# First loads of an attention layer in one queue in order of use, and the first weights split on ScalarE and VectorE

### What is the reference?

```python
q = jnp.einsum('bpd,hde->bphe', x, W_Q) + b_Q      # k and v alike
scores = jnp.einsum('bqhe,bkhe->bhqk', q, k) / ATTN_SCALE
scores = jnp.where(causal, scores, IGNORE)
attn = jax.nn.softmax(scores, axis=-1)
z = jnp.einsum('bkhe,bhqk->bqhe', v, attn)
out = jnp.einsum('bqhe,hed->bqd', z, W_O) + b_O
...
x = _layernorm(x + attention(x))
x = _layernorm(x + ffn(x))     # w1 and w2 quantised to -1, 0, 1; exact gelu
```

### What does the change do?

SyncE's queue now takes, without a wait between them: the four chunks of x's first block, the K weights, the second block of x as two halves of two chunks each, the V weights, the third and the fourth block. ScalarE's queue keeps the Q weights and the biases. The first Q and K weights are split by ScalarE (high) and VectorE (low), the V weights still by GpSimd. The second block is split in halves at positions 3.4 and 3.5, and unit q1 waits for each half by itself. TensorE's identity matmuls are 42 for 48 and wait for seven constants, not nine.

```diff
-WARM = 48
+WARM = 42
...
-    return frame(True, False, [(3.9, ("x", 1)), (8.0, ("x", 2)), (13.0, ("x", 3))])
+    return frame(True, False, [(3.4, ("x", 1)), (3.5, ("x", 2)), (8.0, ("x", 3)), (13.0, ("x", 4))])
...
+    X_PARTS = [(0, slice(c, c + 1)) for c in range(C)] + [(1, slice(0, 2)), (1, slice(2, 4)), (2, slice(0, 4)),
+                                                         (3, slice(0, 4))]
+    X_DONE = (C, C + 2, C + 3, C + 4)
...
     def sync(sp, wo_load, zt_load):
-        for c in range(C):
-            sp.dma_start(x_raw[:, 0, c, :], xT[c * P:(c + 1) * P, 0:BANK]).then_inc(x_first[c], 16)
-        for g in range(1, GROUPS):
-            blk = slice(g * BANK, (g + 1) * BANK)
-            if g == 1:
-
-                sp.wait_ge(w_loaded[1], 16)
-            sp.dma_start(x_raw[:, g, :, :], xT.rearrange("(c p) t -> p c t", p=P)[:, :, blk]
-                         ).then_inc(x_loaded[g], 16)
...
+        for n in range(C):
+            load_x(n)
+        load_w(1)
+        load_x(C)
+        load_x(C + 1)
+        load_w(2)
+        load_x(C + 2)
+        load_x(C + 3)
...
     def gpsimd(pool):
-        for n in (1, 2):
-            pool.wait_ge(w_loaded[n], 16)
-            split(first, n)
+        pool.wait_ge(w_loaded[2], 16)
+        split(first, 2)
...
     def scalar(act, wo_hi_part, zt_hi_part):
-        for c in range(C):
-            act.wait_ge(x_first[c], 16)
-            hi_part(x_hi[:, c, 0:BANK], x_raw[:, 0, c, :]).then_inc(x_hi_ready, 1)
+        def w_part_hi(n):
+            act.wait_ge(w_loaded[n], 16)
+            hi_part(w_hi[:, n, :, :], w_raw[:, n, :, :]).then_inc(w_part[n], 1)
+
+        x_part(0)
+        w_part_hi(0)
+        for n in range(1, C):
+            x_part(n)
+        w_part_hi(1)
...
     def vector(dve, wo_lo_part, zt_lo_part):
-        dve.wait_ge(w_loaded[0], 16)
-        dve.tensor_copy(w_hi[:, 0, :, :], w_raw[:, 0, :, :]).then_inc(w_part[0], 1)
-        dve.wait_ge(w_part[0], 1)
-        dve.tensor_tensor(w_lo[:, 0, :, :], w_raw[:, 0, :, :], w_hi[:, 0, :, :].bitcast(F32), ALU.subtract
-                          ).then_inc(w_ready[0], 1)
-        for c in range(C):
+        x_part(0)
+        w_part_lo(0)
+        for n in range(1, C):
+            x_part(n)
+        w_part_lo(1)
...
     def tensor(pe, fill):
-        pe.wait_ge(consts, 9)
+        pe.wait_ge(consts, 7)
         for n in range(WARM):
             nc.tensor.matmul(z_ps[:, 0:P], ident_bf[:], ident_bf[:], start=True, stop=True)
+        pe.wait_ge(consts, 9)
...
-                            pe.wait_ge(x_lo_ready, C + g if g else 1)
+                            pe.wait_ge(x_lo_ready, (1, C + 1, C + 3, C + 4)[g])
...
+                        elif col == 0 and g == 1 and c == 2:
+                            pe.wait_ge(x_lo_ready, C + 2)
```

More of the change, by code:

```diff
@@ L309, in attention_stage @@
     shift, acc, z_ps = banks[5], banks[6], banks[7]
-    x_loaded = [sem(f"x_loaded{g}") for g in range(GROUPS)]
-    x_first = [sem(f"x_first{c}") for c in range(C)]
+    X_PARTS = [(0, slice(c, c + 1)) for c in range(C)] + [(1, slice(0, 2)), (1, slice(2, 4)), (2, slice(0, 4)),
+                                                         (3, slice(0, 4))]
+    X_DONE = (C, C + 2, C + 3, C + 4)
+    x_loaded = [sem(f"x_loaded{n}") for n in range(len(X_PARTS))]
     x_hi_ready = sem("x_hi_ready")
@@ L409, in sync, with load_x, load_w @@
     def sync(sp, wo_load, zt_load):
-        for c in range(C):
-            sp.dma_start(x_raw[:, 0, c, :], xT[c * P:(c + 1) * P, 0:BANK]).then_inc(x_first[c], 16)
-        for g in range(1, GROUPS):
-            blk = slice(g * BANK, (g + 1) * BANK)
-            if g == 1:
-                sp.wait_ge(w_loaded[1], 16)
-            sp.dma_start(x_raw[:, g, :, :], xT.rearrange("(c p) t -> p c t", p=P)[:, :, blk]
-                         ).then_inc(x_loaded[g], 16)
+        x_v = xT.rearrange("(c p) t -> p c t", p=P)
+        def load_x(n):
+            g, cs = X_PARTS[n]
+            sp.dma_start(x_raw[:, g, cs, :], x_v[:, cs, g * BANK:(g + 1) * BANK]).then_inc(x_loaded[n], 16)
+        def load_w(n):
+            sp.dma_start(w_raw[:, n, :, :], w_dram[n][0, :, :].rearrange("(c p) e -> p c e", p=P)
+                         ).then_inc(w_loaded[n], 16)
+        for n in range(C):
[6 more added lines that the diff above has]
+        load_x(C + 3)
         f_v = [f.rearrange("(n p) d -> n p d", p=P) for f in (f1, f2)]
@@ L454, in run @@
                     if frame_head.reg is None and frame_head.add == 0 and n == 0:
-                        sp.wait_ge(x_lo_ready, C + GROUPS - 1)
+                        sp.wait_ge(x_lo_ready, len(X_PARTS))
                     head.wait(sp, f_summed, 2, n)
@@ L548, in hi_part, with x_part @@
             return nc.scalar.activation(out, src, ACT.Identity, bias=bias)
[L550 to L559, removed]
-        for c in range(C):
-            act.wait_ge(x_first[c], 16)
-            hi_part(x_hi[:, c, 0:BANK], x_raw[:, 0, c, :]).then_inc(x_hi_ready, 1)
+        act.dma_start(w_raw[:, 0, :, :], w_dram[0][0, :, :].rearrange("(c p) e -> p c e", p=P)
+                      ).then_inc(w_loaded[0], 16)
+        act.dma_start(b_raw[:, 0:3], bqkv[0, :, :]).then_inc(b_loaded, 16)
+        def x_part(n):
+            g, cs = X_PARTS[n]
+            act.wait_ge(x_loaded[n], 16)
+            hi_part(x_hi[:, cs, g * BANK:(g + 1) * BANK], x_raw[:, g, cs, :]).then_inc(x_hi_ready, 1)
+        def w_part_hi(n):
[6 more added lines that the diff above has]
+        w_part_hi(1)
         act.wait_ge(b_set, 3)
@@ L593, in run @@
                 elif kind == "x":
-                    x_part(n)
+                    x_part(C + n - 1)
                 elif kind == "v":
@@ L606, in run @@
                     if frame_head.reg is None and frame_head.add == 0 and slot_ring[at] >= EVEN:
-                        act.wait_ge(x_lo_ready, (slot_ring[at] - EVEN) // 4 + C)
+                        act.wait_ge(x_lo_ready, X_DONE[(slot_ring[at] - EVEN) // 4])
                     hi_part(slot(head.parity, n)[:, 0:w], score[bank_ring[at]][:, 0:w]).then_inc(copied, 1)
@@ L637, in vector, with x_part, w_part_lo @@
     def vector(dve, wo_lo_part, zt_lo_part):
-        def x_part(g):
+        def x_part(n):
+            g, cs = X_PARTS[n]
             blk = slice(g * BANK, (g + 1) * BANK)
-            dve.wait_ge(x_hi_ready, C + g)
-            dve.tensor_tensor(x_lo[:, :, blk], x_raw[:, g, :, :], x_hi[:, :, blk].bitcast(F32), ALU.subtract
+            dve.wait_ge(x_hi_ready, n + 1)
+            dve.tensor_tensor(x_lo[:, cs, blk], x_raw[:, g, cs, :], x_hi[:, cs, blk].bitcast(F32), ALU.subtract
                               ).then_inc(x_lo_ready, 1)
-        dve.wait_ge(w_loaded[0], 16)
-        dve.tensor_copy(w_hi[:, 0, :, :], w_raw[:, 0, :, :]).then_inc(w_part[0], 1)
-        dve.wait_ge(w_part[0], 1)
-        dve.tensor_tensor(w_lo[:, 0, :, :], w_raw[:, 0, :, :], w_hi[:, 0, :, :].bitcast(F32), ALU.subtract
-                          ).then_inc(w_ready[0], 1)
-        for c in range(C):
-            dve.wait_ge(x_hi_ready, c + 1)
-            dve.tensor_tensor(x_lo[:, c, 0:BANK], x_raw[:, 0, c, :], x_hi[:, c, 0:BANK].bitcast(F32), ALU.subtract
-                              ).then_inc(x_lo_ready, 1)
+        def w_part_lo(n):
+            dve.wait_ge(w_part[n], 1)
+            dve.tensor_tensor(w_lo[:, n, :, :], w_raw[:, n, :, :], w_hi[:, n, :, :].bitcast(F32), ALU.subtract
+                              ).then_inc(w_ready[n], 1)
+        x_part(0)
[3 more added lines that the diff above has]
+        w_part_lo(1)
         dve.wait_ge(b_set, 3)
@@ L786, in run @@
                         if frame_head.reg is None and frame_head.add == 0 and col == 0:
-                            pe.wait_ge(x_lo_ready, C + g if g else 1)
+                            pe.wait_ge(x_lo_ready, (1, C + 1, C + 3, C + 4)[g])
                         ring_free(pe, head, ("unit", n))
-                    if frame_head.reg is None and frame_head.add == 0 and n == 0 and c:
-                        pe.wait_ge(x_lo_ready, c + 1)
+                    if frame_head.reg is None and frame_head.add == 0:
+                        if n == 0 and c:
+                            pe.wait_ge(x_lo_ready, c + 1)
+                        elif col == 0 and g == 1 and c == 2:
+                            pe.wait_ge(x_lo_ready, C + 2)
                     nc.tensor.matmul(out[:], w_hi[:, col, c, :], x_hi[:, c, blk], start=(c == 0), stop=False)
```

### Where does the old version spend its time?

How to read it: one execution, slowest core, us unless ns; L and a number is a source line. 1 busy time by engine, 2 the same in 40 slices (tenths; PEclk the granted TensorE clock), 3 DMA queues, 4 the chain that set the end, 5 groups by cost and what they waited for, 6 DMA issues and landing times.

```text
span 1922.6 us, 33387 instructions
## 1 busy us (share of the span) xinstructions
PE 1869.7 (97%) x9138; PEld 1540.0 (80%) x9138; DVE 1576.1 (82%) x2833; ACT 1207.7 (63%) x2383; POOL 983.9 (51%) x907
## 2 busy tenths in 40 slices
PE   8999999999999999999999999999987699999998
PEld 7888888888888888888888888878875588888886
DVE  5989899999999898989989999889898566645554
ACT  4777777777777777777777777777776112222221
POOL 2556566666666666656556666666656222211110
PEclk9999999999999999999999999999998799999999
DMA  4101111111110111101111111111032555401100
GB/s 131 40 23 51 27 47 34 46 33 51 29 51 23 51 38 36 51 23 51 28 45 39 46 34 50 24 50 29 28 99 61 181 202 186 142 28 44 44 22 23
DMA packets 103047, 107.58 MB, mean 56 GB/s; under 512 B 16608, under 2 KB 73952, under 8 KB 100832
## 3 DMA queue, kind: packets, MB, share of 16 engines
q1 hardware_dynamic: 99872, 100.59, 17.7%
q0 software_dynamic: 1280, 4.20, 0.6%
q10 hardware_dynamic: 1728, 0.79, 0.1%
HBM read 80.25 MB, written 25.30 MB: 55 GB/s over the span
## 4 chain that ended last, share of the span: by engine, by line
PE 92%; DVE 4%; DMA 2%; issue 2%; ACT 1%; POOL 0%; SPq 0%; ACTq 0%; DVEq 0%; POOLq 0%
PE bank L792 9%; PE bank L794 9%; PE bank L793 9%; PE bank L858 7%; PE bank L824 6%; PE bank L825 6%; PE bank L823 6%; PE bank L860 6%; PE bank L859 6%; PE bank L1423 3%; PE bank L1424 3%; PE bank L1163 3%; PE bank L1164 3%; PE bank L1165 3%; PE bank L1407 3%; PE bank L1408 3%
## 5 line engine op out<-in xcount | busy, mean ns | idle before, releaser
L531 POOL TENSOR_TENSOR lo_odd<-p_odd,p_hi 128x512 fp32r<-128x512 f32 (+1 forms) x352 | 395.1, 1135 | 298.1 <-DVE bank L730 117.6
L531 POOL TENSOR_TENSOR lo_even<-p_even,p_hi 128x512 fp32r<-128x512 f32 (+3 forms) x288 | 326.9, 1146 | 228.4 <-ACT p_hi L547 91.4
L792 PE MATMUL bank<-x_hi,w_hi 128*128 128x512 f32 x768 | 320.5, 417 | 3.3 <-DVE x_lo L642 2.5
L700 DVE TENSOR_TENSOR top<-bank,top 128x512 f32<-128x512 f32 (+2 forms) x528 | 308.7, 585 | 10.6 <-ACT p_odd L547 5.0
L794 PE MATMUL bank<-x_hi,w_lo 128*128 128x512 f32 x768 | 302.4, 394 | 0.0
L793 PE MATMUL bank<-x_lo,w_hi 128*128 128x512 f32 x768 | 301.4, 392 | 0.0
L858 PE MATMUL bank<-p_hi,v_hi 128*128 128x512 f32 (+3 forms) x640 | 250.5, 391 | 5.4 <-ACT z_raw L547 2.4
L860 PE MATMUL bank<-p_hi,v_lo 128*128 128x512 f32 (+3 forms) x640 | 234.7, 367 | 0.0
L824 PE MATMUL bank<-q_lo,k_hi 128*128 128x512 f32 (+3 forms) x640 | 233.0, 364 | 0.0
L823 PE MATMUL bank<-q_hi,k_hi 128*128 128x512 f32 (+3 forms) x640 | 232.3, 363 | 0.6 <-DVE top L700 0.6
L825 PE MATMUL bank<-q_hi,k_lo 128*128 128x512 f32 (+3 forms) x640 | 232.8, 364 | 0.0
(11 more groups left out here) (125 smaller groups left out, 3999.9 us busy)
## 6 DMA issues: line engine op xcount, KB each, us to landing
rinv_all<-rinv_scratch SPq DMA_DIRECT2D x64, 256.0 KB, 4.0
z_scratch<-z_raw SPq DMA_DIRECT2D x64, 256.0 KB, 2.4
zt_raw<-z_scratch SPq DMA_DIRECT2D x16, 1024.0 KB, 4.8
f_raw<-in_w SPq DMA_DIRECT2D x16, 256.0 KB, 4.2
f_raw<-in_w2T SPq DMA_DIRECT2D x16, 256.0 KB, 2.6
wo_raw<-in_wo SPq DMA_DIRECT2D x8, 512.0 KB, 3.3
x_t<-in_x SPq DMA_DIRECT2D x16, 256.0 KB, 4.9
f_raw<-in_w1T SPq DMA_DIRECT2D x8, 512.0 KB, 3.1
```

The lines of the kernel that those rows point to most:

```text
L531: pool.tensor_tensor(slot(s, n, True)[:, 0:w], slot(s, n)[:, 0:w], p_hi[:, n % PRING, 0:w].bitcast(F32), ALU.subtract).then_inc(lo_done, 1)
L792: nc.tensor.matmul(out[:], w_hi[:, col, c, :], x_hi[:, c, blk], start=(c == 0), stop=False)
```

### How long did it take before?

| what | before |
|---|---|
| median of 3 runs | 1924.18 us |
| lowest, highest | 1923.65, 1924.56 us |
| the profiled execution, own time | 1924.27 us |
| its span in the profile | 1922.6 us |
| mean granted TensorE clock | 0.987 |
| TensorE busy | 1869.7 us, 97% |
| VectorE busy | 1576.1 us, 82% |
| ScalarE busy | 1207.7 us, 63% |
| GpSimd busy | 983.9 us, 51% |

### Did it help?

The edit hardly moved the run time (-0.21%).

The changed kernel takes 1919.93 us (median of 14 runs, 1919.30 to 1921.16) where the kernel before takes 1924.18 us (14 runs, 1921.98 to 1925.79): 4.25 us less, a ratio of 0.9979 with a 95% interval of 0.9971 to 0.9986. The forecast was 1919.4 us in a range of 1917.8 to 1922.2. The profiled execution has a span of 1918.2 us for 1922.6 before.

What follows compares the result with a forecast made beforehand. TensorE, busy for 97% of the span, was taken as the bound, so early losses last to the end: 0.9 + 0.8 + 2.4 + 1.7 = 5.8 us, less about 1 us, leaves 4.8 us and 1919.4 us, range 1917.8 to 1922.2.

Steps and rivals of the forecast that it cites:

- The gap between k0 and q1: Unit q1's 2.5 us wait: first half lands before 10 us, ready near 12.5 us when k0 ends; gains 2.4 us.
- The first two terms: TensorE's start: identity matmuls end near 6.8 us, 0.9 us earlier; q0's 0.83 us wait for its last chunk vanishes.
- The clock: After the gap before q1: with no gap, no drop to 0.50 from about 17.7 to 21.1 us; gains 1.7 us.
- What comes back: First score tiles wait about 1 us in all for VectorE's maxima and low parts; third block lands near 14 us.

### Why was the prediction right in its result and wrong in two of its terms?

The forecast was 1919.4 us, from four gains of 0.9, 0.8, 2.4 and 1.7 us (5.8 together) less 1 us given back; 1919.93 us was measured. TensorE's work starts with three projection units of twelve matmuls each: q0 and k0 (Q and K of the first block of x) and q1 (Q of the second block); the score tiles follow.

**The main cause.** In the kernel before, TensorE stood idle for 2.5 us between k0 and q1, waiting for the second block of x as one piece, and then ran for 3.4 us at the lower clock. With the block in halves q1 starts 2.60 us earlier (14.51 for 17.11 us), and the clock stays at its upper level, which brings another 1.69 us by the first score tile (17.26 for 21.55 us). Of these 4.29 us, 0.8 are lost again by the sixth score tile, and the 3.5 us that are left are carried, within 0.15 us, to 1226 us. With everything of the change kept but the second block loaded and split as one whole, the kernel took 1923.35 us, against 1924.16 of the kernel before, and was 0.13 us ahead of it at 61 us: the halves are what the gain hangs on. The load, the splits and the waits of q1 were made whole together, so what each brings alone is open.

**The gap between k0 and q1, forecast at 2.4 us: right in size, wrong in its times.** From the start of k0 to that of q1 the kernel before takes 5.42 us and the changed one 2.85, so the term measured 2.57 us. But the step said that the first half would land before 10 us, at the 384 GB/s of a later stretch, and be ready near 12.5 us, when k0 ends. It landed at 11.65 us, since the DMA engines moved 281 GB/s from 4 to 8 us and 354 GB/s from 8 to 11.65 us, and it was ready at 14.0 us. q1 started at 14.51 us, since k0 had started late too. Even a k0 that ended at 12.7 us would have left q1 waiting until 14.0 us, if nothing else had changed.

**The first two terms, 0.9 us for fewer identity matmuls and 0.8 us for q0's wait: the step that failed.** In the two traces q0 started 0.94 us earlier, and its last chunk 1.49 us earlier (9.40 for 10.89 us): VectorE made that chunk's low part in 0.69 us, where it had taken 1.64 us beside GpSimd. But only 0.03 us of it reached the next unit. The K weights, moved behind x in one queue, landed at 10.2 us instead of 7.7, k0 waited 1.30 us for their low part, and started at 11.66 us for 11.69. The forecast counted the K load only as something out of x's way and didn't ask when k0 would need it. With the 48 identity matmuls put back k0 started at the same 11.66 us and the time was 1919.59 us, so an earlier q0 had no worth. Nor is the 0.94 us all the change's: with those 48 put back q0 started at 7.05 us, 0.26 us later than with 42, as the same 48 matmuls took 5.04 us in one execution and 4.36 and 4.26 us in two others. And in the kernel before an earlier q0 alone wins nothing: in a run that adds only matmuls behind k0 to it, q0 happened to start at 6.96 us, waited 1.62 us instead of 0.83 for its last chunk, and k0 started at 11.70 us. With the K load alone moved back to ScalarE's queue k0's wait went and three waits for x, 1.6 us, took its place; the time was 1919.61 us.

**The clock, forecast at 1.7 us: right.** It measured 1.69 us. That the idle stretch brings the lower clock was tested by filling it: the kernel before with 24 useless matmuls there kept a granted clock of 1.00 and needed 2.85 us instead of 4.44 for the same twelve matmuls, although it took 1927.71 us in all, because of pauses that came hundreds of microseconds later. The two kernels that stood idle for 2.5 and 3.4 us fell to 0.50, at 17.7 and at 16.7 us; those whose waits were 1.6 us and less did not. This agrees with the Trainium skill, page "TensorE: Matmul & The Clock Gate", Part 1, by which "the default state is throttled, and activity releases the throttle".

**What comes back, forecast at 1 us: right in size, and in part in its reason.** It measured 0.78 us by 61 us. The step named the third block, to land near 14 us with TensorE over 5 us ahead; it landed at 16.6 us with TensorE 4.3 us ahead. Its 2.29 us of low parts do stand on VectorE ahead of the first maxima, but the maximum for which the sixth score tile waited stood behind the 2.28 us of the fourth block, and 0.3 us were lost at the fourth tile, for a copy behind ScalarE's high parts of the fourth block. With the splits of both blocks placed later these waits went, unit q2 waited 0.49 us for the third block instead, and only 0.2 us were won by 61 us.

**The one queue.** With all first loads queued as before, and the halves and the split of the weights kept, the kernel took 1919.90 us: the new order brings nothing at the end that can be measured, though it starts q1 1.0 us sooner.

**The sum that came out.** 0.03 + 2.57 + 1.69 - 0.78 = 3.51 us, not 4.8. The measured 4.25 us lie between because 0.8 us more appear elsewhere: between 1226 and 1245 us, where the loop over heads ends, the kernel before pauses 0.67 us on issue (idle with no producer that the profile shows) and the changed one doesn't:

```profile
1242.78 0.49 PE L803 MATMUL bank<-ident,vt 128*128 128x128 f32 x3 [0.67 <-issue]
```

All five kernels run with 42 identity matmuls ahead of the loop gained this 0.8 us there, and so did the one with 48 and 24 more; the changed kernel with 48 paused for 0.95 us instead and yet ended no later (1919.59 us), making up 1.1 us behind it. The kernel with the second block whole, which gained almost nothing else, gained it too, and its median is 0.8 us under that of the kernel before, less than its interval can tell from nothing. So whether this 0.8 us belongs to the measured gain is open, and the nearness of the forecast to the result is in part luck: a first pair of terms, 1.7 us, that was worth nothing and a later gain that was not forecast.

### What carries over to other kernels?

Follow an early gain to the next unit and ask which other input that unit waits for: here 1.5 us won in the first unit ended at a weight load that the same change had put at the back of the queue. Where TensorE waits for a load and two splits in series, halves let the three overlap: here that took 2.6 us out of a gap, and the 1.7 us of the lower clock behind it went too. Putting one load forward can move the wait to another: with the K weights back on the other queue 1.3 us of waiting for them became 1.6 us of waiting for x. And before a rate is used for a landing time, read it in the stretch in which the load will run: here the changed kernel reached 385 GB/s only after 11.65 us.

### What did the runs show of the hardware that was not expected?

- Instructions ahead of a loop can cost time inside it. 24 more matmuls ahead of it brought a pause without any producer at each of five returns, 0.6 to 1.2 us as recorded, and moved the loop's landmarks back by 5.3 us, more than the clock had given. Neither the kernel before nor the changed one has these pauses. Why they pause here and not in the others was not tried.
- The same 256 KB of K weights, issued at 1.93 us on ScalarE's queue behind the Q weights and the biases, landed at 7.7 us; issued at 2.72 us on SyncE's queue, behind four chunks of x, at 10.2 us. The third block, issued at 5.06 us, was 11.55 us on its way and landed 1.1 us later than before, when its issue had come at 8.19 us. By the Trainium skill, page "DMA: Bandwidth & Descriptors", section "Queues, rings and completion order", each DMA engine takes turns between the queue rows that have work. The traces agree in so far as the K load came sooner from the second queue, with 256 KB and the biases ahead of it, than from the queue that held the 1 MB of x.
- VectorE's subtractions got longer while GpSimd split weights beside them: one chunk of x took 1.15 us (with the first loads as before) and 1.64 us (in the kernel before) for 0.69, a half block 1.53 us for 1.23, a whole block 3.06 us for 2.29, and GpSimd's own subtraction 2.13 us for 1.30.
